# First prologue section of an RWKV-then-attention kernel rebuilt, with a new order for the first step

### What is the reference?

```python
# layer 0, per batch (b of 8), T = 128 rows, E = 256 channels, H = 32 heads of S = 8
xn = _ln(x, ln1_w, ln1_b)
sx = _token_shift(xn, state[:, i1])
xxx = jnp.tanh((xn + sx * maa_x) @ maa_w1).reshape(b, l, 5, 1, EXTRA_MAA)
xxx = jnp.matmul(xxx, maa_w2).reshape(b, l, 5, E)
x5 = xn[:, :, None] + sx[:, :, None] * (maa_stack + xxx)
w = jnp.exp(-jnp.exp(time_decay + jnp.tanh(x5[:, :, 1] @ decay_w1) @ decay_w2))
r = (x5[:, :, 3] @ Wr.T).reshape(b, l, H, S)
k = (x5[:, :, 0] @ Wk.T).reshape(b, l, H, S)
v = (x5[:, :, 2] @ Wv.T).reshape(b, l, H, S)
g = jax.nn.silu(x5[:, :, 4] @ Wg.T)
def step(s, rkvw):
    r_t, k_t, v_t, w_t = rkvw
    a = k_t[:, :, :, None] * v_t[:, :, None, :]
    out = jnp.einsum('bhk,bhkd->bhd', r_t, u * a + s)
    return (a + w_t[:, :, :, None] * s, out)
_, outs = jax.lax.scan(step, s0, xs)
...
att = ((a4 - m) * jax.lax.rsqrt(var + EPS)).reshape(b, l, E) * gn_w + gn_b   # per head
x = x + att * g @ Wo.T
...
x = x + rr * (kk @ ffn_Wv.T)          # rr, kk from ln2(x), shifted
# layer 1: attention, 16 heads of 64, over 256 positions of z = x and u = ctx
h = Wqkv @ z + Winj @ u ; q, k, v = split(h)
prob = softmax(((q + r_w_bias) . k) / 8); out = ln(Wo @ (prob . v) + bo + z)
```

### What does the change do?

In `pro0` the stages `kr` and `vg` are replaced by `k0`, `v0`, `r0`, `g0` and `v0b`. Each writes an attention bank of its own and has its own semaphores. VectorE spreads the values of half 0 from PSUM, ScalarE those of half 1 and the copy `v_sb`. In `pro1`, the root of batch 0's group norm is taken by ScalarE (`Sqrt`), and VectorE forms the reciprocal and one Newton step; the bonus sums go to `qk_ps` before the turned sums. `vr3`, `scan1`, `scan2` and `scan3` of batch 1 leave `pro1` for the step `first` (names with a +), which gets an order of its own; the steps after it keep theirs. The filler table is new, with units of one float32 matmul everywhere, and `ident_r` goes. Not shown: new buffers and semaphores, and calls and waits for the renamed stages.

```diff
+FRONT0 = [name for name in FRONT if name not in ("kr", "vg")] + ["v0", "k0", "r0", "g0", "v0b"]
...
+FIRST_SCHEDULE = {(0, 'start'): ['ln1', 'scan1+', 'vr3+', 'xhat', 'V00'], (0, 'a'): ['xT'], (0, 'b'): ['scan2+', 'V01', 'mixin'], (0, 'c'): ['scan3+'], (1, 'a'): ['mix0', 'mix1'], (1, 'c'): ['red', 'yh'], (2, 'a'): ['V10'], (2, 'c'): ['mix2'], (3, 'a'): ['hrstd'], (3, 'b'): ['attT', 'dec1'], (3, 'c'): ['dec2', 'wo', 'kr', 'xhat2', 'takex', 'vg'], (4, 'a'): ['x2T', 'V11'], (4, 'b'): ['vr0'], (5, 'a'): ['vr1', 'scan0', 'scan1', 'vr2'], (5, 'b'): ['kkrr'], (6, 'a'): ['scan2'], (7, 'a'): ['vr3'], (7, 'c'): ['ffn', 'scan3']}
+LEFT = ["vr1+", "vr2+", "vr3+", "scan0+", "scan1+", "scan2+", "scan3+"]
...
-
-BEFORE = {'pro0': ['ln1', 'xhat', 'xT', 'mixin', 'mix0', 'takex', 'mix1', 'mix2', 'dec1', 'dec2', 'kr', 'vg', 'vr0', 'scan0', 'vr1', 'vr2', 'scan1', 'scan2', 'vr3', 'scan3'], 'pro1': ['red', 'ln1', 'xhat', 'yh', 'xT', 'mixin', 'mix0', 'hrstd', 'mix1', 'attT', 'mix2', 'dec1', 'wo', 'dec2', 'kr', 'xhat2', 'x2T', 'vg', 'vr0', 'takex', 'scan0', 'vr1', 'scan1', 'kkrr', 'vr2', 'vr3', 'scan2', 'ffn', 'scan3']}
+FIRST_ORDER = [name for p in range(NP) for phase in ("start", "a", "b", "c")
+               for name in FIRST_SCHEDULE.get((p, phase), [])]
+
+
+BEFORE = {'pro0': ['ln1', 'xhat', 'xT', 'mixin', 'mix0', 'mix1', 'mix2', 'takex', 'dec1', 'k0', 'v0', 'dec2', 'vr0', 'r0', 'scan0', 'vr1', 'v0b', 'g0', 'scan1', 'vr2', 'vr3', 'scan2', 'scan3'], 'pro1': ['red', 'ln1', 'xhat', 'yh', 'hrstd', 'xT', 'attT', 'mixin', 'wo', 'mix0', 'xhat2', 'mix1', 'mix2', 'dec1', 'x2T', 'dec2', 'kr', 'vg', 'takex', 'kkrr', 'vr0', 'scan0', 'vr1', 'ffn', 'vr2']}
...
-    "pro0": FRONT, "pro1": FRONT + BACK, "first": FRONT + BACK + L1_STAGES,
...
 
-FILL = {('pro0', 'xT'): 9, ('pro0', 'mixin'): 9, ('pro0', 'dec2'): 1, ('pro0', 'vr2'): 5, ('pro1', 'red'): 17, ('pro1', 'vr0'): 7, ('pro0', 'scan1'): 5, ('pro0', 'vr0'): 8, ('pro1', 'mixin'): 9, ('pro1', 'mix1'): 4, ('pro0', 'mix1'): 5, ('pro1', 'xT'): 11, ('pro1', 'scan3'): 12, ('pro1', 'mix0'): 3, ('pro1', 'scan2'): 5, ('pro1', 'attT'): 6, ('pro0', 'scan2'): 3, ('pro1', 'scan0'): 5, ('pro0', 'vr3'): 5, ('pro1', 'ln1'): 1, ('pro1', 'vr3'): 1, ('pro1', 'dec1'): 3, ('pro1', 'kkrr'): 1, ('pro1', 'mix2'): 2, ('pro1', 'vr2'): 3}
+FILL = {('pro0', 'xT'): 6, ('pro0', 'mixin'): 7, ('pro0', 'vr2'): 4, ('pro1', 'red'): 13, ('pro1', 'mixin'): 6, ('pro0', 'mix1'): 3, ('pro1', 'xT'): 10, ('pro1', 'scan0'): 6, ('pro0', 'vr3'): 7, ('pro1', 'dec1'): 2, ('pro0', 'takex'): 2, ('pro1', 'xhat2'): 5, ('pro1', 'hrstd'): 7, ('pro0', 'scan3'): 3, ('pro0', 'scan2'): 2, ('pro1', 'vr1'): 1, ('pro1', 'kkrr'): 3, ('pro1', 'mix1'): 2, ('pro0', 'ln1'): 1, ('pro0', 'scan0'): 2, ('pro1', 'vr2'): 3, ('pro0', 'mix0'): 2, ('pro1', 'vr0'): 1}
 SLOTS = {'pe': ['scores', 'a', 'project', 'turn', 'b', 'attend', 'c'], 'act': ['exp0', 'qk', 'exp1', 'a', 'turned', 'b', 'c', 'attended', 'norm'], 'dve': ['max0', 'max1', 'a', 'qk', 'b', 'sums', 'turned', 'c'], 'pool': ['b', 'a', 'norm', 'c'], 'pe0': ['attend6', 'turn', 'project', 'start', 'attend7'], 'act0': ['turned', 'attend6', 'qk', 'start', 'attend7'], 'dve0': ['turned', 'start', 'qk']}
 SECTIONS = {
-    "pro0": BEFORE["pro0"], "pro1": BEFORE["pro1"], "first": ORDER, "loop": ORDER, "pre": ORDER, "last": ORDER,
+    "pro0": BEFORE["pro0"], "pro1": BEFORE["pro1"], "first": FIRST_ORDER, "loop": ORDER, "pre": ORDER, "last": ORDER,
...
+        def turned_rows(section, name, c):
+
+            n = name[4]
+            if name.endswith("+"):
+                left = f"vr{n}+" in FIRST_ORDER
+                return use("first", f"vr{n}+", 0) if left else use("pro1", f"vr{n}", -1)
+            return at(section, f"vr{n}", c)
...
                     mix_add(section, c, int(name[3]))
-                if name == "vg":
...
-                if name in ("scan0", "scan1", "scan2", "scan3"):
+                if name.startswith("scan"):
                     receive(c, int(name[4]))
-                if name == "yh":
+                if name == "yh" and section != "pro1":
...
+            def first_front(name):
+
+                if name == "v0b":
+                    act.wait_ge(spread0_s[0], 2)
+                    act.activation(v_sb[:, :], qk_ps[:, 0, :], ACT.Copy).then_inc(v_s, 1)
+                    for n in (2, 3):
+                        dst, src = spread_v(n, qk_ps[:, 0, :])
+                        act.activation(dst, src, ACT.Copy).then_inc(spread0_s[1], 1)
+                if name == "k0":
+                    act.wait_ge(k0_s, 1)
+                    act.activation(kr_sb[:, 0, :, :], s_ps[0][:, 0, :].rearrange("p (t n) -> p t n", t=ET),
+                                   ACT.Copy).then_inc(key0_s, 1)
+                if name == "r0":
+                    act.wait_ge(r0_s, 1)
+                    act.activation(kr_sb[:, 1, :, :], s_ps[1][:, 0, :].rearrange("p (t n) -> p t n", t=ET),
+                                   ACT.Copy).then_inc(rec0_s, 1)
+                if name == "g0":
+                    act.wait_ge(g0_s, 1)
+                    g = t_ps[0][:, 0, :].rearrange("p (t n) -> p t n", t=ET)
+                    act.activation(g_sb[:, :, :], g, ACT.Copy)
+                    act.activation(gate[:, :, :], g, ACT.Tanh, scale=0.5).then_inc(gate0_s, 1)
...
+            def first_root():
+
+                act.wait_ge(gn_s, 7)
+                act.activation(hroot[:, 0, :], hve[:, :], ACT.Sqrt).then_inc(hroot_s, 1)
...
             act.wait_ge(setup, 1)
             act.activation(warm[:, :], carrier[:, 0:1], ACT.Exp)
-            act.wait_ge(setup, START_STEPS)
-            act.activation(ident_r[:, :], ident[:, :], ACT.Copy).then_inc(round_s, 1)
             act.wait_ge(in_cst, 16)
...
 
+            def first_spread():
+
+                dve.wait_ge(v0_s, 1)
+                for n in range(2):
+                    dst, src = spread_v(n, qk_ps[:, 0, :])
...
-                ps, free = l0_scratch(section, c, "yh")
                 n = 7 * c
                 y, cent, tmp = heads(att[:, :]), heads(xhat2[:, :]), bonus_v[:, :]
-                dve.tensor_tensor(heads(tmp), heads(v_sb[:, :]), spread(ps[:, E:E + H0]), ALU.mult).then_inc(gn_s, 1)
+                if section == "pro1":
+                    dve.wait_ge(bsum_s, 1)
+                    dve.wait_ge(v_s, 1)
+                    sums = qk_ps[:, 0, 0:H0]
+                else:
+                    ps, free = l0_scratch(section, c, "yh")
+                    sums = ps[:, E:E + H0]
+                dve.tensor_tensor(heads(tmp), heads(v_sb[:, :]), spread(sums), ALU.mult).then_inc(gn_s, 1)
+                ps, free = l0_scratch(section, c, "yh")
...
+
+            def first_group_rstd():
+
+                r, e = hroot[:, 0, :], hroot[:, 1, :]
+                done = 0
+
+                def after(ins):
+                    nonlocal done
+                    done += 1
+                    ins.then_inc(step_s, 1)
+                    dve.wait_ge(step_s, done)
+
+                dve.wait_ge(hroot_s, 1)
+                after(dve.reciprocal(r, r))
+                after(dve.tensor_tensor(e, r, r, ALU.mult))
+                after(dve.scalar_tensor_tensor(e, e, -0.5, hve[:, :], ALU.mult, ALU.mult))
+                dve.scalar_tensor_tensor(hrstd[:, :], e, 1.5, r, ALU.add, ALU.mult).then_inc(hrstd_s, 1)
...
+                elif name == "v0":
+                    pe.wait_ge(x5_s, 2)
+                    tokens_first(qk_ps[:, 0, :], l0_weight("Wv"), x5[:, SLOT_V]).then_inc(v0_s, 1)
+                    return
+                elif name == "k0":
+                    pe.wait_ge(x5_s, 1)
+                    channels_first(s_ps[0][:, 0, :], l0_weight("Wk"), x5[:, SLOT_K]).then_inc(k0_s, 1)
+                    return
+                elif name == "r0":
+                    pe.wait_ge(x5_s, 2)
+                    channels_first(s_ps[1][:, 0, :], l0_weight("Wr"), x5[:, SLOT_R]).then_inc(r0_s, 1)
+                    return
+                elif name == "g0":
+                    pe.wait_ge(x5_s, 3)
+                    channels_first(t_ps[0][:, 0, :], l0_weight("Wg"), x5[:, SLOT_G]).then_inc(g0_s, 1)
+                    return
...
-                elif name in ("vr0", "vr1", "vr2", "vr3"):
+                elif name.startswith("vr"):
 
                     n = int(name[2])
-                    pe.wait_ge(vrep_s, 4 * c + n + 1)
+                    if section == "pro0":
+                        pe.wait_ge(spread0_s[n // 2], n % 2 + 1)
+                    else:
+                        pe.wait_ge(vrep_s, 4 * c + n - 3)
...
                     pe.wait_ge(bonus_s, c + 1)
+                    first = section == "pro1"
+                    sums = qk_ps[:, 0, :] if first else scratch(section, b, name)
+                    for t in range(ET):
+                        o = t * HT if first else E + t * HT
+                        ins = pe.matmul(sums[:, o:o + HT], bonus[:, t, :], head_ones[:, HT:2 * HT], start=True, stop=True)
+                    if first:
```

(95 more changed lines are left out.)

### Where does the old version spend its time?

One profiled execution on the slowest core, in us unless ns is written; L12 is line 12 of the kernel. 1 busy time (PEld: TensorE's weight loads), 2 busy tenths in 40 slices (PEclk: granted clock), 3 DMA queues, 4 the chain that ended last, 5 costly groups with the idle time before them and its releaser, 6 DMA issues.

```text
span 564.4 us, 12572 instructions
## 1 busy us (share of the span) xinstructions
PE 549.4 (97%) x4408; PEld 441.2 (78%) x4408; DVE 371.4 (66%) x896; ACT 356.9 (63%) x1090; POOL 210.8 (37%) x239
## 2 busy tenths in 40 slices
PE   7999989999999999999999999999999999999995
PEld 7988868787887778777887779778887777777673
DVE  3556775876778675876678666886678567544652
ACT  1304167874787557874787558773777567856781
POOL 3463462344415263344415263353514252211311
PEclk9999999999999999999999999999999999999998
DMA  6840000000000000000000000000000000000000
GB/s 214 334 170 10 2 2 1 2 20 2 1 2 2 28 0 0 0 28 0 0 0 0 28 0 0 0 22 6 0 0 0 20 0 2 2 10 1 1 11 9
DMA packets 6077, 13.11 MB, mean 23 GB/s; under 512 B 992, under 2 KB 4640, under 8 KB 5280
## 3 DMA queue, kind: packets, MB, share of 16 engines
q1 hardware_dynamic: 6048, 12.72, 6.3%
HBM read 11.67 MB, written 1.05 MB: 23 GB/s over the span
## 4 chain that ended last, share of the span: by engine, by line
PE 93%; DVE 4%; POOL 2%; ACT 1%; issue 1%; POOLq 0%; DVEq 0%; ACTq 0%
PE o_ps L1187 11%; PE qk_ps L1136 11%; PE s_ps L1162 10%; PE t_ps L1175 10%; PE qk_ps L1137 10%; PE scr L1151 9%; PE scr L1011 5%; PE scr L1018 5%; PE o_ps L1273 5%; PE scr L1196 4%; PE scr L1086 3%; PE scr L1048 2%; PE scr L1037 1%; PE scr L1024 1%; PE scr L1093 1%; POOL hrstd L444 1%
## 5 line engine op out<-in xcount | busy, mean ns | idle before, releaser
L588 ACT ACTIVATE prob<-s_ps,nmax 128x256 f32<-128x256 f32 x256 | 118.9, 474 | 31.9 <-DVE nmax L853 31.9
L853 DVE TENSOR_REDUCE nmax<-s_ps 128x2 f32<-128x512 f32 x128 | 82.4, 685 | 55.9 <-PE s_ps L1162 55.8
L457 POOL TENSOR_TENSOR prob<-prob,rden 128x512 f32<-128x512 f32 x64 | 66.5, 1040 | 119.5 <-DVE rden L861 119.5
L1136 PE MATMUL qk_ps<-z_sb,wqk_sb 128*128 128x128 f32 x512 | 102.2, 281 | 0.0
L1137 PE MATMUL qk_ps<-u_sb,wqk_sb 128*128 128x128 f32 x512 | 99.1, 275 | 0.0
L1136 PEld LDWEIGHTS qk_ps<-z_sb,wqk_sb 128*128 128x128 f32 x512 | 78.1, 191 | 4.2
L1137 PEld LDWEIGHTS qk_ps<-u_sb,wqk_sb 128*128 128x128 f32 x512 | 77.7, 192 | 0.0
L421 POOL TENSOR_TENSOR chain<-states,kr_sb 128x512 f32<-128x512 f32 x32 | 40.4, 1266 | 97.7 <-DVE states L768 97.7
L1187 PE MATMUL o_ps<-probT,v_sb 128*64 128x256 f32 x512 | 69.4, 392 | 1.0 <-DVE probT L857 1.0
L1175 PE MATMUL t_ps<-ident,prob 128*128 128x128 f32 x512 | 66.9, 274 | 0.4 <-POOL prob L457 0.3
L444 POOL TENSOR_TENSOR hrstd<-hve,minus_half 128x32 f32<-128x32 f32 x8 | 43.5, 5435 | 55.2 <-DVE hve L796 55.2
(11 more groups left out here) (136 smaller groups left out, 1034.0 us busy)
## 6 DMA issues: line engine op xcount, KB each, us to landing
l0w_sb<-in_l0w SPq DMA_DIRECT2D x2, 1024.0 KB, 6.6
wqk_sb<-in_wqkv SPq DMA_DIRECT2D x1, 2048.0 KB, 9.2
wqk_sb<-in_winj SPq DMA_DIRECT2D x1, 2048.0 KB, 13.6
x_sb<-in_x SPq DMA_DIRECT2D x8, 128.0 KB, 2.1
u_in<-in_ctx_in SPq DMA_DIRECT2D x8, 128.0 KB, 2.1
wv_sb<-in_wqkv SPq DMA_DIRECT2D x1, 1024.0 KB, 16.1
wv_sb<-in_winj SPq DMA_DIRECT2D x1, 1024.0 KB, 17.9
out_z<-o_sb SPq DMA_DIRECT2D x8, 128.0 KB, 1.7
```

What stands on the lines that cost most here:

```text
L457: pool.tensor_tensor(x, x, r, ALU.mult).then_inc(norm_s[h], 1)
L588: last = act.activation(prob[:, par, h, it, :], s_ps[h][:, it, :], ACT.Exp, bias=nmax[:, par, h, it:it + 1], accum_out=prob_sum[:, par, h, ...
L853: dve.tensor_reduce(nmax[:, p % 2, h, :], s_ps[h][:, :, :], AX.X, ALU.max, negate=True).then_inc(max_s, 1)
L1136: pe.matmul(dst, wqk_sb[:, 0, lt, o], z_sb[:, lt * P:(lt + 1) * P], start=True, stop=False)
```

### What were the times without the change?

| | before |
|---|---|
| median of 3 runs | 566.46 us |
| profiled execution, own time | 566.09 us |
| span of its trace | 564.4 us |
| mean granted TensorE clock | 0.996 |
| PE busy | 549.4 us (97%) |
| DVE busy | 371.4 us (66%) |
| ACT busy | 356.9 us (63%) |
| POOL busy | 210.8 us (37%) |
| chain that ended last | PE 93%, DVE 4%, POOL 2%, ACT 1%, issue 1% |

### What did the forecast say?

The prediction took TensorE to bound the prologue, much of its work being fillers. Its terms, -9.3 (fillers) + 1.5 (new idle) - 1.7 (first step) = -9.5 us, gave 557.0 us, range 554.0 to 561.0.

### Faster or slower?

Faster: a run takes 1.4% less time than it did.

The changed kernel takes 558.02 us (median of 4 runs, 558.02 to 558.10) beside 566.02 us for the one before on the same chip. The ratio is 0.9859, 95% interval 0.9842 to 0.9877: faster by 1.4%, 8.0 us. The span of the profiled execution is 556.4 us, after 564.4.

The account below looks back on a forecast made before the run.

Parts of the forecast that it names:

- Prologue: Two prologue sections: 84 filler records fewer on TensorE save 9.3 us, less 1.5 us allowed for new TensorE idle time.
- the path: Batch 0's real dependencies through the prologue: expected to shrink by 8 to 10 us, nearly as much as the fillers.
- The root: Batch 0's group norm: the 5.43 us GpSimd power becomes a square root and four VectorE operations, some 1.6 us.
- The fear that ScalarE's two table loads: Milder miss, around batch 0's root: both ScalarE table loads, 1.28 us each, lie on the path, giving 559.6 us.
- Values and keys first: Batch 0's prologue: two engines spread values straight from PSUM, so the first scan starts about 3 us earlier.
- Scans moved out of the prologue: End of prologue: three scans and receives of batch 1 no longer stand between batch 0 and its z; no separate size.
- First step: First step: first value projection and missing group norm fill 1.7 of 2.24 us TensorE idle; the moved turn cancels out.
- The rival: Fewer fillers, longer gaps: clock falls to 1.2 GHz over 12 us of matmuls, adding 12 us: 569 us; slower: 0.03.

### Why was the prediction right, and which step was off?

The forecast was 557.0 us, 9.5 us less than before; the kernel takes 558.02, 8.0 us less. The main cause of the gain is that batch 0's chain of real dependencies through the prologue became 7.1 us shorter up to its result z, which the first projection needs. Another 0.8 us are fillers that used to run on past the finished z. So the first projection starts at 56.59 instead of 64.46 us. The filler matmuls, cut from 140 units to 98, were fitted to the gaps that were left.

**Prologue, forecast -7.8 us (9.3 us of fillers less, 1.5 us of new idle time): measured -7.87.** The sum came out, but its form hid the cause, and that it is met within 0.1 us is partly luck. It was built on TensorE's filler count, with the dependencies as a condition. With only the fillers cut, 140 to 98 units, the kernel before became slower, 572.0 beside 565.7 us; so the count by itself is worth nothing. Inside the sum, TensorE's busy time up to the first projection fell by 8.6 us (59.75 to 51.17) and not 9.3, and new idle time was 0.7 us and not 1.5: two errors of nearly the same size, which cancel. And the path, forecast 8 to 10 us shorter, is 7.1 us shorter up to z. Part of the missing filler time lies at the very start, where in the profiled executions matmuls took 421 ns each up to about 6.4 us before and up to 8.0 us after: eight records fewer ahead of the first mixing matmul (30 for 38) brought it only 0.25 us forward (8.46 for 8.71), not the 0.9 that they cost at the full rate.

**The root, forecast 1.6 us instead of 5.43: right.** From the variance to the normalised rows it takes 1.35 us; before, 5.82. With the root put back on GpSimd and the gap filled, so that the clock stays up, the kernel takes 562.1 us: the root is worth 4.1 us by that, 3.7 by the start of the first projection. It is the largest part that a run isolates. The fear that ScalarE's two table loads, 1.28 us each, would lie on the path did not come true: the first ran ahead of the root's wait, the second (36.42 to 37.70) behind the step that scales the normalised rows, and while TensorE was still at the matmuls whose tanh needed it:

```profile
36.42 1.28 ACT L545 ACT_TABLE_LOAD   x1
38.15 0.38 ACT L545 ACTIVATE xxx<-scr 128x256 f32<-128x256 f32 x1 [0.45 <-PE scr L1133]
```

**Values and keys first, forecast a first scan about 3 us earlier: 3.80 us earlier.** With batch 0's keys and values computed as before, the kernel is 2.5 us slower (560.2 us), and the first projection 2.0 us later. The gain shrinks from 3.8 to 2.5 us by the end of the reduction, since on VectorE the second scan stands behind the bonus and the gate; it starts 2.95 us earlier, at 21.93 for 24.88.

**Scans moved out of the prologue: right in sign, but the share of the scans is open.** The forecast had three scans and receives of batch 1 no longer standing between batch 0 and its z. With the end of the second prologue section in its old order, the first projection comes 4.5 us later and the kernel takes 563.9 us, 5.9 to 6.2 us more; 1.4 us of that are a longer first step, where the granted clock is down. But that order also puts batch 0's feed-forward matmuls back behind two value turns of batch 1, and in the trace 3.4 of the 4.5 us are there when VectorE gets their result; only 1.1 us are left for VectorE's work ahead of z. So the new place of these matmuls counts for more than the scans. The three parts put back one at a time give 4.1, 2.5 and 4.5 us of path, 11.1 together, and the whole change 8: they don't add up. Each was put back alone into the new kernel, and the third at least costs more there than it did in the old one: from the inputs of the feed-forward part to the end of z it took 10.7 us before, 9.2 after, and 14.0 with the old end in the new kernel.

**First step, forecast -1.7 us: this is the step that failed; it takes as long as before, 61.74 and 61.78 us.** The forecast had the first value projection and the missing group norm fill 1.7 us of TensorE's idle time, with the turn of batch 1's values that moved there set off against the same saving in the prologue. Over that step TensorE's idle time fell only from 2.24 to 1.48 us, 0.8 and not 1.7, and its busy time grew from 59.50 to 60.30 us, the moved turn (0.45 us) among it. So one wait went and another came. Waits of TensorE from the first projection on, before and then after:

```profile
PE scr L1037 <- DVE xin L723: 1.6, 1, 1.6
PE s_ps L1162 <- DVE k_lo L848: 0.7, 1, 0.7
```

```profile
PE s_ps L1282 <- DVE k_lo L940: 0.7, 1, 0.7
PE scr L1164 <- ACT dtanh L549: 0.5, 1, 0.5
```

The 1.6 us wait for the token-mix input is gone. The 0.7 us wait for the first scores' last input, `k_lo`, is as long as before, although the value projection now stands ahead of it, because `k_lo` itself comes later on VectorE:

```profile
67.68 0.41 DVE L848 SCALAR_TENSOR_TENSOR k_lo<-qk_ps,k_hi 128x256 fp32r<-128x256 f32 x1
```

```profile
61.01 0.41 DVE L940 SCALAR_TENSOR_TENSOR k_lo<-qk_ps,k_hi 128x256 fp32r<-128x256 f32 x1
```

It ends 4.8 us after the first projection starts, and before 3.6 us. VectorE now does a scan and its products for batch 1 just ahead of it. I take that for the cause; no run took this work away with the rest of the order kept.

**The rival, a granted clock at 1.2 GHz for 12 us of matmuls: it did not happen here, but its mechanism is real.** The changed kernel's stretches show 1.00 and its mean is 0.998. Without any fillers it takes 566.7 us, 9.0 us more, with the clock at 0.50 from 36 to 52 us; the kernel before with 42 units fewer fell to 0.50 after a 4 us slice with 1.36 us of matmuls. In the changed kernel no wait of TensorE in the prologue is longer than 0.6 us once the first matmul has started: the chain got shorter where the fillers were taken away. The Trainium skill, TensorE: Matmul & The Clock Gate, Part 1, says that an idle engine is gated to 1.2 GHz and a busy one gets 2.4. These runs agree that the clock falls in gaps, to 0.50, and stays at 1.00 where the gaps are filled; but behind a gap it stood at 0.50 for 8 us in which TensorE was busy 3.98 and 4.00 of 4 us.

### What carries over to other kernels?

Fillers that keep TensorE busy are no measure of what can be saved: follow the real dependencies to find the gain, and resize the fillers to the new gaps in the same change. After any change that makes TensorE wait longer, look at the granted clock behind the wait before judging the idea; here the clock was about 2.3 of the 6.3 us that the root, and 1.4 of the 5.9 us that the old end of the prologue, seemed to cost. Putting back one part of a change can put back a second one with it: compare the traces before giving the whole difference to the part you had in mind. Work moved off a critical stretch has to be counted where it lands, on its own engine and on the one that waits for it.

### What did the runs show of the hardware?

More filler matmuls can mean less time. Twenty filler units, 4.4 us of TensorE at 0.22 us a unit (two records of 0.110 us), set into a 4.7 us wait, took the kernel from 0.9971 to 0.9931 of before, 2.3 us.

The clock came back late and at different times. With fewer fillers in the kernel before, TensorE was busy 3.98 and 4.00 of 4 us from 32 to 40 us, and still had 0.50. At the start of the program the fillers took 421 ns each at first and 275 ns later, although the clock column shows 1.00 throughout; the two profiled executions switched at different times. Fillers issued between 5.9 and 7.2 us, before and then after the change:

```profile
L1273 PE MATMUL o_ps<-ident x8: 274/276/421, 5.9 to 7.1; 128*128 128x128 f32 x8
```

```profile
L1394 PE MATMUL o_ps<-ident x7: 421/421/422, 5.9 to 7.2; 128*128 128x128 f32 x7
```

The three numbers are the shortest, median and longest in ns. That fewer fillers made the rise come later does not follow. The profiled executions of four of the experiments start with the same stages and the same fillers as the changed kernel, whose first 275 ns matmul starts at 8.0 us; theirs start at 5.0 (root on GpSimd, gap filled), 6.5 (keys and values as before), 7.0 (nothing moved into the first step) and 7.5 us (root on GpSimd). What decides it is open.
